# A transformer block over token pairs: the loop over pairs written out, ScalarE writing the high piece of q and k, and new engine orders

## The chip, the cores and the metric

The program runs on one core of a Trainium2 chip. Its time is what the device needs for one execution, in microseconds. One execution was also recorded by the hardware profiler, and its rows are what this text reads. In them PE is the matrix engine (its weight loads, PEld, overlap it), DVE is VectorE, ACT is ScalarE, POOL is GpSimd, and SP is the engine that issues all DMAs here.

## The reference

64 token kernels of a state-space model are computed first (64 tokens of width 512 for each of 64 batches), and joined with 77 text tokens to sequences of 141 tokens. Then comes one transformer block:

```
h = concat([ssm_kernel(A, B, x, log_dt), txt], axis=1)      # (64, 141, 512)
h = h + attention(layernorm(h))    # 32 query heads in 8 groups, head width 16, softmax over 141 keys
h = h + ffn(layernorm(h))          # 512 x 512, weights rounded to -s, 0, +s
```

## The kernel before

The first stage (`state_space_kernel`, the first 550 us or so) is not touched. The second, `blocks`, works through the 64 batches as 32 pairs. A pair's 282 rows are held as three tiles of 94 rows, or, transposed, as 282 columns. Numbers that go into a matmul are held in fp16 as two pieces, a high one (the value rounded) and a low one (what the rounding left).

Each engine executes its own list of steps, `ORDER[engine]`. A step is written `KIND.k.b@off`: kind, index, batch of the pair, and to which pair it belongs, counted from the current slot. So a slot works on up to seven pairs at once: `LOAD.0.0@4` loads the rows of the pair four slots ahead, `F.0.0@-2` is the last matmul of the pair two slots behind. The lists repeat every slot. `slots` lays out the slots of one engine: slots -4 to 3 and 28 to 33 are emitted as straight code, slots 4 to 27 as 12 turns of a hardware loop (`eng.Fori`) with two slots in its body. All five engines have this loop. In it, the values that waits compare with are computed from the loop's register.

The steps of one pair, in order:
- `LN1*`: first layer norm. DVE takes statistics and normalizes, ACT writes the high piece, POOL the low piece. `T1` transposes both pieces on PE; DVE copies them out.
- `QK.0` to `QK.4`: four matmul groups for q and one for k (L899, 12 matmuls each), into one of two banks `p_gen`. ACT adds the bias into an fp32 tile, `qk_f` in the profile (L1034). DVE casts that into the high piece in `qk_pieces` (step `QKP` of DVE, L1176) and POOL subtracts it and writes the low piece (step `QKP` of POOL, L1097).
- `SPILL` writes the pieces to DRAM, `QKLOAD` reads them back as stacks with the two pieces in different rows, which take part in one matmul.
- `S`: scores of which only the row maxima are taken (PE L962 and L959, DVE L1213), `MP`, `MT`: the maxima are split and transposed, `MMOVE` puts them into the stack by DMA.
- `E`: scores once more, transposed, with the maximum subtracted (PE L984, L989), and their exponentials on ACT (L1051).
- `PV*`: probabilities times v, and row sums (PE L1008 to L1019), `INV*` on DVE, `OUT*`: high piece on ACT (L1064), low piece on POOL (L1112).
- `Oa`, `O`: output matmul (L928), added on DVE to `h_again`, which `RELOAD` brings anew from DRAM and to which POOL adds the bias (`BO`, L1088).
- `LN2*`, `T2`, `F` (L938), `STORE`.

The two banks of `p_gen` are used in turn by T1, T2, QK, F, V, O and MT, in the order in which PE has them; a step waits until the bank's previous content was taken (`free_bank`). The tests that guard `qk_pieces` against being overwritten too early (the spill of two pairs before, the last use of its k columns) stand before the first DVE cast of a pair.

Of the kernel before, what the change touches and what calls it, by code (L numbers as in the profile page):

```python
# [632 lines left out]
def parse(text):  # L633

    steps = []
    for word in text.split():
# [9 lines left out]
    """),
    "PE": parse("""
        S.2.1@0 PV0.0.1@-1 Oa.2.0@-2 O.2.0@-2 E.15.1@-1 S.3.1@0 E.16.1@-1 V.0.0@1 E.17.1@-1 S.4.1@0 E.0.0@0 E.1.0@0 S.5.1@0
        PV1a.0.1@-1 E.2.0@0 S.6.1@0 E.3.0@0 PV1b.0.1@-1 E.4.0@0 PV1.0.1@-1 E.5.0@0 V.1.0@1 E.6.0@0 S.7.1@0 E.7.0@0 S.8.1@0
        T2.0.0@-2 E.8.0@0 E.9.0@0 T2.1.0@-2 E.10.0@0 F.0.0@-2 S.9.1@0 E.11.0@0 PV0a.0.0@0 F.1.0@-2 S.10.1@0 E.12.0@0 S.11.1@0  # L650
        E.13.0@0 T1.0.0@2 T1.1.0@2 PV0b.0.0@0 S.12.1@0 E.14.0@0 S.13.1@0 T2.2.0@-2 T1.2.0@2 E.15.0@0 S.0.0@1 E.16.0@0 PV0.0.0@0
        S.1.0@1 MT.0.1@0 E.17.0@0 QK.0.0@2 S.2.0@1 S.3.0@1 QK.1.0@2 E.0.1@0 S.4.0@1 E.1.1@0 S.5.0@1 QK.2.0@2 F.2.0@-2
        PV1a.0.0@0 S.6.0@1 S.7.0@1 PV1b.0.0@0 S.8.0@1 QK.3.0@2 S.9.0@1 PV1.0.0@0 E.2.1@0 S.10.0@1 E.3.1@0 QK.4.0@2 S.11.0@1
        E.4.1@0 Oa.0.0@-1 S.12.0@1 E.5.1@0 E.6.1@0 O.0.0@-1 S.13.0@1 E.7.1@0 E.8.1@0 Oa.1.0@-1 E.9.1@0 E.10.1@0 O.1.0@-1
        S.0.1@1 E.11.1@0 S.1.1@1 E.12.1@0 MT.0.0@1 PV0a.0.1@0 E.13.1@0 E.14.1@0 PV0b.0.1@0
    """),
    "ACT": parse("""
        LN2P.1.0@-2 E.5.0@0 E.6.0@0 E.7.0@0 E.8.0@0 E.9.0@0 E.10.0@0 E.11.0@0 LN1P.2.0@2 LN2P.2.0@-2 E.12.0@0 OUT1.0.1@-1
        E.13.0@0 E.14.0@0 E.15.0@0 E.16.0@0 E.17.0@0 QK.0.0@2 E.0.1@0 QK.1.0@2 E.1.1@0 QK.2.0@2 OUT0.0.0@0 XREM.0.0@2 QK.3.0@2
        E.2.1@0 E.3.1@0 QK.4.0@2 E.4.1@0 E.5.1@0 E.6.1@0 E.7.1@0 E.8.1@0 E.9.1@0 E.10.1@0 E.11.1@0 E.12.1@0 LN1P.0.0@3 E.13.1@0  # L660
        E.14.1@0 OUT1.0.0@0 E.15.1@0 LN1P.1.0@3 E.16.1@0 E.17.1@0 E.0.0@1 E.1.0@1 OUT0.0.1@0 E.2.0@1 E.3.0@1 LN2P.0.0@-1
        E.4.0@1
# [661 lines left out]
```

## Time and profile before

| | |
|---|---|
| three runs | 2402.58, 2415.48, 2416.18 us (median 2415.48) |
| the profiled execution | 2398.69 us, of which the profile's span is 2397.0 us |
| PE busy in the span | 2238.1 us (93%) |
| DVE, ACT, POOL busy | 1688.7 us (70%), 986.9 us (41%), 825.2 us (34%) |
| mean granted clock of PE | 0.974 |

The profiled execution is 16.8 us shorter than the median of the runs. The spans of matmuls in the profile are modelled at their ends, so a busy PE says that it had work, not that it ran at its peak. "issue" names time in which an engine waited for nothing that the profile shows.

### The profile page before, as it was taken

What the parts mean: (1) busy time and instruction counts of PE and PEld (TensorE: products, weight loads), DVE (VectorE), ACT (ScalarE), POOL (GpSimd) and SP (SyncE); (2) the same over time, 40 slices, a digit from 0 to 9 for tenths busy, and PEclk for the clock granted to TensorE, in tenths of its full rate; (3) what the DMA queues carried; (4) which work ended last, traced back from release to release, by engine and by line L of the source; (5) the groups of instructions that cost most, each with busy time, mean ns of one, the idle gap of its engine ahead of it and who ended that gap; (6) DMA issues with size and microseconds to landing.
All of it is one profiled execution on the core that took longest, in us unless ns stands there. A gap on an engine that the chain in (4) does not pass through costs nothing.

```text
span 2397.0 us, 61756 instructions
## 1 busy us (share of the span) xinstructions
PE 2238.1 (93%) x21792; PEld 1612.0 (67%) x21792; DVE 1688.7 (70%) x3704; ACT 986.9 (41%) x2026; POOL 825.2 (34%) x933
## 2 busy tenths in 40 slices
PE   6999999993899999999999999999999999999997
PEld 6999999992566665666565656666666666566654
DVE  5444444462788777878787877878788878788774
ACT  2333333331454444444443444444444444344441
POOL 6000000002234333444343434444444434344333
PEclk9999999996999999999999999999999999999999
DMA  3111001104455454444443444445454444444431
GB/s 99 32 27 31 21 14 31 31 18 82 71 76 85 75 88 74 80 72 72 72 87 57 88 72 73 78 78 85 82 91 73 72 72 87 65 79 73 75 54 33
DMA packets 119899, 157.33 MB, mean 66 GB/s; under 512 B 22480, under 2 KB 70736, under 8 KB 119568
## 3 DMA queue, kind: packets, MB, share of 16 engines
q1 hardware_dynamic: 119696, 154.24, 36.4%
q8 instruction: 174, 2.85, 0.5%
q14 instruction: 29, 0.24, 0.0%
HBM read 103.03 MB, written 49.97 MB: 64 GB/s over the span
## 4 chain that ended last, share of the span: by engine, by line
PE 69%; issue 3%; DVE 2%; DMA 2%; SPq 1%; POOL 0%; ACT 0%; DVEq 0%; ACTq 0%
PE p_gen L928 11%; PE p_gen L899 10%; PE p_gen L938 7%; PE p_scores_t L984 6%; PE p_scores L962 6%; PE p_attn_out L1008 6%; PE p_row_sums L1012 5%; PE p_gen L917 3%; PE p_gen L890 3%; PE p_row_sums L1017 3%; PE p_scores_t L989 3%; PE p_attn_out L1019 3%; PE p_scores L959 2%; DMA k_stack_max<-stack_scratch 2%; PE p_scores_t L991 1%
## 5 line engine op out<-in xcount | busy, mean ns | idle before, releaser
L1051 ACT ACTIVATE probs_t<-p_scores_t,f_exp 128x282 f32<-128x282 f32 (+1 forms) x1152 | 535.6, 494 | 748.5 <-PE p_scores_t L984 650.2
L1213 DVE TENSOR_REDUCE row_max<-p_scores 128x3 f32<-128x423 f32 (+1 forms) x896 | 493.2, 567 | 178.8 <-PE p_scores L962 101.4
L928 PE MATMUL p_gen<-wo_t,attn_out_t 128*94 128x512 f16 x1152 | 281.2, 386 | 0.0
L962 PE MATMUL p_scores<-k_stack_max,q_stack 96*128 96x141 f16 x2048 | 232.6, 228 | 49.1 <-issue 30.6
L984 PE MATMUL p_scores_t<-q_stack,k_stack_exp 96*128 96x282 f16 x1024 | 273.1, 289 | 3.7 <-ACT probs_t L1051 2.3
L899 PE MATMUL p_gen<-normed_t,wq_t 128*128 128x282 f16 x1920 | 262.6, 287 | 1.5 <-ACT qk_f L1034 0.8
L962 PEld LDWEIGHTS p_scores<-k_stack_max,q_stack 96*128 96x128 f16 x2048 | 158.3, 98 | 149.3 <-issue 59.4
L1097 POOL TENSOR_TENSOR qk_pieces<-qk_f,qk_pieces 128x282 f16<-128x282 f32 x160 | 113.4, 709 | 348.6 <-DVE qk_pieces L1176 348.6
L1080 POOL TENSOR_TENSOR normed_pieces<-h_rows,normed_pieces 94x512 f16<-94x512 f32 x96 | 111.1, 1159 | 328.9 <-ACT normed_pieces L1058 328.8
L899 PEld LDWEIGHTS p_gen<-normed_t,wq_t 128*128 128x128 f16 x1920 | 184.9, 98 | 44.8 <-issue 1.0
L928 PEld LDWEIGHTS p_gen<-wo_t,attn_out_t 128*94 128x94 f16 x1152 | 143.7, 125 | 90.8 <-issue 7.9
L1034 ACT ACTIVATE qk_f<-p_gen,bq,f_qkv 128x282 f32<-128x282 f32 x160 | 93.6, 585 | 235.7 <-PE p_gen L899 233.8
L938 PE MATMUL p_gen<-wf_t,normed_t 128*94 128x512 f16 x768 | 186.4, 387 | 2.1 <-DVE normed_t L1161 2.1
L1012 PE MATMUL p_row_sums<-probs_t,ones_half 128*32 128x282 f32 x2048 | 179.9, 404 | 5.0 <-issue 4.9
L1088 POOL TENSOR_TENSOR h_again<-h_again,bo 94x512 f32<-94x512 f32 x96 | 121.9, 1271 | 174.2 <-DMA h_again<-in_txt 174.2
L1008 PE MATMUL p_attn_out<-probs_t,v_pad 128*32 128x282 f32 x2048 | 178.7, 417 | 1.2 <-ACT probs_t L1051 1.2
L346 PE MATMUL s_pq<-step_krylov,step_t 128*128 128x129 f32 (+6 forms) x896 | 178.4, 293 | 0.0
L984 PEld LDWEIGHTS p_scores_t<-q_stack,k_stack_exp 96*128 96x128 f16 x1024 | 92.7, 98 | 93.2 <-ACT probs_t L1051 29.2
L345 PE MATMUL s_pa<-step_t,step_krylov 128*128 128x128 f32 x768 | 151.5, 280 | 0.0
L1235 DVE RECIPROCAL row_sum_inv<-p_row_sums 128x94 f32<-128x94 f32 x128 | 94.6, 739 | 74.5 <-PE p_attn_out L1019 74.4
L513 DVE COPY step_krylov<-s_pq 128x512 f32<-128x512 f32 x112 | 77.5, 692 | 96.7 <-PE s_pq L346 96.1
L203 POOL TENSOR_TENSOR a_raw<-a_raw,half_steps 128x512 f32<-128x512 f32 x16 | 16.8, 1048 | 371.8 <-DVE half_steps L371 371.2
(163 smaller groups left out, 4269.3 us busy)
## 6 DMA issues: line engine op xcount, KB each, us to landing
q_stack<-stack_scratch SPq DMA_DIRECT2D x128, 282.0 KB, 8.0
stack_scratch<-qk_pieces SPq DMA_DIRECT2D x32, 705.0 KB, 3.4
out_h<-h_after_attention SPq DMA_DIRECT2D x96, 160.0 KB
k_stack_max<-stack_scratch SPq DMA_DIRECT2D x128, 70.5 KB, 9.0
k_stack_exp<-stack_scratch SPq DMA_DIRECT2D x128, 70.5 KB, 11.7
kernel_tokens<-k_out SPq DMA_DIRECT2D x32, 256.0 KB, 3.7
h_rows<-kernel_tokens SPq DMA_DIRECT2D x32, 128.0 KB
h_rows<-in_txt SPq DMA_DIRECT2D x32, 128.0 KB
```

Source lines behind the costliest of these rows:

```text
L345: pe.matmul(pa[c][:, h, :], nx[c][:, h, 0:P], dt_[c][:, h, :], start=True, stop=True)
L346: ins = pe.matmul(pq[c][:, h, 0:P + n], dt_[c][:, h, :], nx[c][:, h, 0:P + n], start=True, stop=True)
L899: ins = pe.matmul(gen[bank_of(kind, k)][:, 0:2 * S], T.wq[:, lw, f, k, :], xt[1][:, lx, f, :], start=(n == 0), stop=(n == 3 * KB - 1))
L928: ins = pe.matmul(gen[bank_of("O", k)][0:TILE, :], ot[p.par][:, lo_, r, TILE * k:TILE * k + TILE], T.wo[:, lw, r, :], start=(r == 0 and n ...
L938: ins = pe.matmul(gen[bank_of(kind, k)][0:TILE, :], xt[2][:, lx, f, TILE * k:TILE * k + TILE], T.wf[:, f, :], start=(n == 0), stop=(n == 2 ...
L962: ins = pe.matmul(dst, lhs, ks[0:MROWS, g, S * b:S * b + S], start=True, stop=True)
L984: ins = pe.matmul(pst[k % 2][:, 0:2 * S], T.ks_exp[p.par][0:MROWS, g, S * b:S * b + P], T.qs[p.par][0:MROWS, g, c0:c0 + 2 * S], start=True ...
L1008: pe.matmul(pso[rows, 0:2 * S], T.v_pad[p.par][:, b, parity, rows], pt[b][:, 2 * q + parity, cols], start=(parity == 0), stop=False, skip_ ...
L1012: pe.matmul(psd[rows, 0:2 * S], T.ones_half[:, parity, :], pt[b][:, 2 * q + parity, cols], start=(parity == 0), stop=False, skip_group_che ...
L1051: act.activation(pt[b][0:rows, g, 2 * S * h:2 * S * h + 2 * S], pst[k % 2][0:rows, 0:2 * S], ACT.Exp, scale=T.f_exp[0:rows, 0:1]).then_inc ...
L1088: pool.tensor_tensor(hr[:, k, :], hr[:, k, :], T.bo[0:TILE], ALU.add).then_inc(bias_added[1], 1)
L1213: dve.tensor_reduce(mx[:].rearrange("p r g -> p (r g)")[:, j0:j0 + n], psc[k % 2][:, 0:S * n].rearrange("p (j t) -> p j t", j=n), AX.X, AL ...
```

## The change

Three things change.

1. `slots` emits every slot from -4 to 33 as straight code; no engine has a loop over pairs any more. All values that waits compare with are constants.
2. DVE's step `QKP` is gone. ACT's step `QK` now has two activations that both read the bank: the first writes the high piece in fp16 into `qk_pieces`, the second the fp32 tile, as before. The guards of `qk_pieces` move from DVE's step to ACT's step `QK.0`, ahead of the first activation. POOL's `QKP` waits for both activations.
3. All four lists of compute engines and SP's list are new. The slot begins at another point of the same cycle of work, and some steps have other neighbours.

```diff
         def slots(eng, emit):
-            turns = range((3 - REACH[0]) // 2, (PAIRS - REACH[1]) // 2)
-            for i in range(-REACH[1], 2 * turns.start):
-                emit(Pair(None, i))
-            with eng.Fori(turns.start, turns.stop) as turn:
-                emit(Pair(turn, 0))
-                emit(Pair(turn, 1))
-            for i in range(2 * turns.stop, PAIRS - REACH[0]):
+            for i in range(-REACH[1], PAIRS - REACH[0]):
                 emit(Pair(None, i))
...
                         if kind == "QK":
                             act.wait_ge(done["QK"], p.at(R + 1, k + 1))
+                            if k == 0 and not (p.turn is None and p.off < 2):
+                                act.wait_ge(spilled[p.par], p.half(16))
+                                act.sem_inc(q_gate, 1)
+                                act.wait_ge(e_done, p.at(2 * NEU, 2 - 3 * NEU))
+                                act.sem_inc(q_gate, 1)
+                                act.wait_ge(k_rem_ready, p.at(2, -2))
+                            src = gen[bank_of(kind, k)][:, 0:2 * S]
+                            if k < R:
+                                hi = qn[p.par][:, 0, 0:QC].rearrange("p (b r t) -> p b r t", b=2, r=R)[:, :, k, :]
+                                hi_src = src.rearrange("p (b t) -> p b t", b=2)
+                            else:
+                                hi, hi_src = qn[p.par][:, 0, QC:], src
+                            act.activation(hi, hi_src, ACT.Identity, bias=T.bq[:, k:k + 1], scale=T.f_qkv[:, 0:1]).then_inc(q_hi, 1)
                             if not (p.first() and k < 2):
-                                act.wait_ge(q_hi, p.at(R + 1, k - 1))
                                 act.wait_ge(q_lo, p.at(R + 1, k - 1))
...
                         elif kind == "QKP":
                             pool.wait_ge(q_hi, p.at(R + 1, k + 1))
+                            pool.wait_ge(taken["QK"], p.at(R + 1, k + 1))
...
-                        elif kind == "QKP":
-                            dve.wait_ge(taken["QK"], p.at(R + 1, k + 1))
...
-                            dve.tensor_copy(dst, y).then_inc(q_hi, 1)
```

The first `QKP` there is POOL's, the second is DVE's, which goes with its three guards. Of the lists, these are the parts of which the prediction speaks. A bar marks where a list ends and begins anew.

```
SP before:   SPILL.0.0@2 STORE.2.0@-2 MMOVE.0.0@1 QKLOAD.0.0@2 RELOAD.0.0@0 LOAD.0.0@4 STORE.0.0@-1 STORE.1.0@-1 MMOVE.0.1@1
SP after:    RELOAD.0.0@-1 STORE.0.0@-2 STORE.1.0@-2 SPILL.0.0@2 MMOVE.0.0@1 STORE.2.0@-2 QKLOAD.0.0@2 LOAD.0.0@4 MMOVE.0.1@1
PE before:   QK.2.0@2 F.2.0@-2 PV1a.0.0@0 S.6.0@1 S.7.0@1 PV1b.0.0@0 S.8.0@1 QK.3.0@2 S.9.0@1 PV1.0.0@0 E.2.1@0 S.10.0@1
             E.3.1@0 QK.4.0@2 S.11.0@1 E.4.1@0 Oa.0.0@-1
PE after:    QK.2.0@2 E.5.1@0 S.10.0@1 S.11.0@1 QK.3.0@2 S.12.0@1 E.6.1@0 S.13.0@1 QK.4.0@2 S.0.1@1 Oa.0.0@-1
POOL before: BO.0.0@0 OUT1.0.1@0 | BF.2.0@-2 QKP.0.0@2 OUT0.0.0@0 BO.1.0@-1 QKP.1.0@2 QKP.2.0@2 LN1.0.0@3 QKP.3.0@2 QKP.4.0@2
POOL after:  BF.2.0@-1 QKP.0.0@3 QKP.1.0@3 | QKP.2.0@2 OUT1.0.1@-1 BO.0.0@-1 QKP.3.0@2 LN1.0.0@3 QKP.4.0@2 BO.1.0@-1
```

## Rows read from the trace of the kernel before

**Rows 1.** The page, busy time of each engine in the span

```profile
PE 2238.1 (93%) x21792; PEld 1612.0 (67%) x21792; DVE 1688.7 (70%) x3704; ACT 986.9 (41%) x2026; POOL 825.2 (34%) x933
```

**Rows 2.** The page, the chain that ended last, shares by engine

```profile
PE 69%; issue 3%; DVE 2%; DMA 2%; SPq 1%; POOL 0%; ACT 0%; DVEq 0%; ACTq 0%
```

**Rows 3.** Waits of PE over the loop, 815:2155: us, times, longest us

```profile
PE p_scores L962 <- issue: 30.6, 11, 3.1
PE p_scores L959 <- issue: 13.9, 6, 2.7
PE p_row_sums L1012 <- issue: 4.0, 7, 0.8
PE p_gen L968 <- DVE row_max_pieces L1222: 0.3, 2, 0.2
```

**Rows 4.** Windows of one slot each: length, busy time by engine, PE clock, DMA

```profile
707.12:759.88 52.76, 52.74 (x551) 34.26 (x550) 44.37 (x97) 25.18 (x53) 23.57 (x28) 1.00 0.49 82
759.88:818.37 58.49, 55.88 (x552) 36.05 (x550) 44.65 (x97) 25.28 (x53) 23.58 (x28) 0.94 0.44 74
...
1043.47:1096.31 52.84, 52.76 (x551) 34.25 (x550) 44.33 (x97) 25.23 (x53) 22.76 (x25) 1.00 0.49 82
1096.31:1152.74 56.43, 53.45 (x551) 34.48 (x550) 44.29 (x97) 25.17 (x53) 24.38 (x30) 1.00 0.45 77
...
2103.11:2157.37 54.26, 53.39 (x551) 34.46 (x550) 44.24 (x97) 25.17 (x53) 23.58 (x28) 1.00 0.48 79
2157.37:2211.09 53.72, 52.81 (x551) 34.26 (x550) 44.47 (x97) 25.18 (x53) 23.57 (x28) 1.00 0.49 80
2211.09:2265.42 54.33, 53.43 (x551) 34.43 (x550) 41.11 (x87) 24.67 (x52) 21.55 (x26) 1.00 0.42 69
```

**Rows 5.** Windows of some 10 us right behind PE's waits, same columns

```profile
930.16:940.00 9.84, 9.84 (x73) 6.40 (x77) 6.83 (x18) 2.88 (x7) 2.01 (x2) 0.83 0.13 26
...
1263.65:1273.00 9.35, 9.35 (x57) 6.22 (x57) 5.37 (x10) 1.89 (x4) 1.15 (x1) 0.70 0.01 2
1289.92:1300.00 10.08, 9.92 (x118) 7.18 (x118) 7.74 (x16) 2.95 (x6) 3.12 (x3) 0.84 0.47 112
1380.66:1390.00 9.34, 9.34 (x64) 6.12 (x65) 6.37 (x16) 2.38 (x5) 1.65 (x2) 0.82 0.07 11
...
2041.53:2051.00 9.47, 9.47 (x57) 6.27 (x57) 5.31 (x9) 1.89 (x4) 1.15 (x1) 0.68 0.01 2
2068.01:2078.00 9.99, 9.99 (x119) 7.30 (x119) 7.09 (x16) 2.96 (x6) 3.14 (x3) 0.83 0.46 115
```

**Rows 6.** Window around one wait of the second kind, same columns

```profile
1170.00:1176.00 6.00, 3.27 (x40) 2.08 (x38) 2.38 (x5) 1.63 (x4) 2.15 (x2) 1.00 1.17 169
```

**Rows 7.** Waits of PE in straight code before the loop, 690:820

```profile
PE p_gen L890 <- issue: 2.6, 1, 2.6
```

**Rows 8.** The page, DMA queue of instructions: packets, MB, share

```profile
q14 instruction: 29, 0.24, 0.0%
```

**Rows 9.** Instruction queues in one turn of the loop, 1714:1823

```profile
q8 instruction: 11, 0.18, 0.7%
```

**Rows 10.** Groups over the loop, 815:2155: busy us, mean ns, idle before

```profile
L1097 POOL TENSOR_TENSOR qk_pieces<-qk_f,qk_pieces 128x282 f16<-128x282 f32 x120 | 84.8, 707 | 243.9 <-DVE qk_pieces L1176 243.9
L1034 ACT ACTIVATE qk_f<-p_gen,bq,f_qkv 128x282 f32<-128x282 f32 x120 | 70.2, 585 | 161.3 <-PE p_gen L899 161.3
...
L1112 POOL TENSOR_TENSOR attn_out_t<-attn_out_f,attn_out_t 128x282 f16<-128x282 f32 x96 | 66.5, 693 | 63.7 <-ACT attn_out_t L1064 63.7
...
L1176 DVE CAST qk_pieces<-qk_f 128x282 f16<-128x282 f32 x120 | 47.4, 395 | 12.0 <-PE p_scores_t L991 12.0
```

**Rows 11.** Timeline of PE in a slot: start us, us, operation

```profile
1027.32 1.61 PE L899 MATMUL p_gen<-normed_t,wq_t 128*128 128x282 f16 x12
1028.86 0.37 PE L959 MATMUL p_scores<-k_stack_max,q_stack 96*32 96x141 f16 x12
1029.16 0.30 PE L984 MATMUL p_scores_t<-q_stack,k_stack_exp 96*128 96x282 f16 x1
```

More of the change, by code:

```diff
@@ L656 @@
+        PV1a.0.1@0 E.2.0@1 PV1b.0.1@0 E.3.0@1 E.4.0@1 PV1.0.1@0 S.10.1@1
     """),
     "ACT": parse("""
[L658 to L661, printed above, removed]
@@ L663 @@
+        E.12.1@0
     """),
     "POOL": parse("""
[L665 to L667 removed]
+        QKP.2.0@2 OUT1.0.1@-1 BO.0.0@-1 QKP.3.0@2 LN1.0.0@3 QKP.4.0@2 BO.1.0@-1 OUT0.0.0@0 OUT1.0.0@0 KREM.0.0@1 BO.2.0@-1
+        LN2.0.0@-1 LN1P.0.0@3 LN2P.0.0@-1 LN1P.1.0@3 LN2P.1.0@-1 LN1P.2.0@3 BF.0.0@-1 LN2P.2.0@-1 BF.1.0@-1 OUT0.0.1@0
@@ L1030, in emit @@
                             act.wait_ge(done["QK"], p.at(R + 1, k + 1))
+                            if k == 0 and not (p.turn is None and p.off < 2):
[11 more added lines that the diff above has]
+                            act.activation(hi, hi_src, ACT.Identity, bias=T.bq[:, k:k + 1], scale=T.f_qkv[:, 0:1]).then_inc(q_hi, 1)
                             if not (p.first() and k < 2):
-                                act.wait_ge(q_hi, p.at(R + 1, k - 1))
                                 act.wait_ge(q_lo, p.at(R + 1, k - 1))
-                            act.activation(yq[k % 2 if p.par == 0 else (k + 1) % 2][:], gen[bank_of(kind, k)][:, 0:2 * S], ACT.Identity,
+                            act.activation(yq[k % 2 if p.par == 0 else (k + 1) % 2][:], src, ACT.Identity,
                                            bias=T.bq[:, k:k + 1], scale=T.f_qkv[:, 0:1]).then_inc(taken["QK"], 1)
@@ L1162, in emit @@
                                             gen16(kind, k)[:, 0:2 * KB * TILE].rearrange("p (l f t) -> p l f t", l=2, f=KB)).then_inc(taken[kind], 1)
-                        elif kind == "QKP":
-                            dve.wait_ge(taken["QK"], p.at(R + 1, k + 1))
-                            if k == 0 and not (p.turn is None and p.off < 2):
-                                dve.wait_ge(spilled[p.par], p.half(16))
-                                dve.wait_ge(e_done, p.at(2 * NEU, 2 - 3 * NEU))
-                                dve.wait_ge(k_rem_ready, p.at(2, -2))
-                            y = yq[k % 2 if p.par == 0 else (k + 1) % 2][:]
-                            if k < R:
-                                dst = qn[p.par][:, 0, 0:QC].rearrange("p (b r t) -> p b r t", b=2, r=R)[:, :, k, :]
-                                y = y.rearrange("p (b t) -> p b t", b=2)
-                            else:
-                                dst = qn[p.par][:, 0, QC:]
-                            dve.tensor_copy(dst, y).then_inc(q_hi, 1)
                         elif kind == "V":
```

40 lines of the change are left out of this document (20 added, 20 removed).

## The prediction

> **What bounds the kernel now.** I read the page first. PE is busy 93% of the span, no other engine more than 70% [rows 1], and the chain that ended last lies on PE for 69% of the span, with 3% of "issue" and no more than 2% of anything else [rows 2]. So the question is what ends PE's idle time in the 24 slots that the loop holds. The waits of PE over the loop answer it [rows 3]: 30.6 us in 11 waits ahead of L962, 13.9 us in 6 ahead of L959 and 4.0 us in 7 ahead of L1012, all "issue", and 0.3 us for DVE. PE waits for no other engine there. It is short of instructions, not of data.
>
> The eleven waits ahead of L962 are the loop's. Twelve turns have eleven ways back to the top, PE's list begins with three matmuls of L962 (`S.2.1@0`), and the waits, 2.8 us each, stand once per turn. The windows of single slots show the same: 52.84 us without such a wait, 56.43 with one [rows 4] (the windows from 1043.47 and 1096.31). The second kind, ahead of L959, comes in the middle of a turn. A window around one of them has the DMA engines full and PE busy 3.27 of 6 us [rows 6]. Such a wait is in the straight code before the loop too, 2.6 us at one place [rows 7]. It doesn't belong to the loop.
>
> **The loop written out.** Removed: eleven waits, 30.6 us, all on PE, with nothing beside them [rows 3].
>
> Behind four of the eleven, PE's granted clock is down to 0.83, 0.70, 0.82 and 0.68 in the next 9 to 10 us [rows 5] (the windows from 930.16, 1263.65, 1380.66 and 2041.53). The engine had stood for about 3 us just before, and of the two levels, 1.2 and 2.4 GHz, it ran at the lower for part of the window. The work lost is window times missing clock: 9.84 x 0.17 = 1.7, 9.35 x 0.30 = 2.8, 9.34 x 0.18 = 1.7, 9.47 x 0.32 = 3.0, together 9.2 us. It goes with the waits, since nothing else stops PE at those places. Sum: 39.8 us. The bound on the small side is 30.6 us, if the clock falls elsewhere instead.
>
> I check this with the slots that are straight code already, and do the same work. The 24 looped slots take from 818.37 to 2157.37, 1339.0 us, or 55.8 each [rows 4] (the end of its second window and the start of the one from 2157.37). The last slot of the loop, behind no way back, and the two straight ones behind it take 54.26, 53.72 and 54.33, mean 54.10. 24 such slots are 1298.5 us, 40.5 less. The two ways agree. The bounds come from the same rows: 24 slots at 52.84 us would be 71 us less. All four straight slots that do full work (52.76, 58.49, 53.72, 54.33) have a mean of 54.83, since one holds a wait of the second kind with a low clock behind it (0.94). 24 of those would be only 23 us less.
>
> What may come in: instruction transfers. One turn brings eleven packets of PE's size on q8 and none on q14 [rows 9]. The whole span has 29 on q14 [rows 8], so the other engines' loop bodies are not brought anew in each turn, and written out they must be. I take this at nothing: in the straight slots no engine but PE shows a wait for "issue", and DVE has 8.5 us to spare per slot (44.37 busy of 52.76) [rows 4]. If it isn't free, the nearest row is PE's own, 2.6 us per wait [rows 7]. One such wait on DVE in each slot could be hidden by the 8.5 us, or pass on to PE in part; I keep up to 1 us a slot, 24 us, for the range. Fewer instructions for the compared values are worth nothing that shows: a straight slot has 52.76, a looped one 52.84 [rows 4].
>
> The Trainium skill (Runtime: NRT & Kernel Launch, section Instruction fetch mechanics) says that instructions are fetched ahead in sequence and that this is hidden, but that a taken branch out of the pages at hand must wait for a fetch. Waits of 2.8 us at each way back agree. That crossing into the next block is hidden the trace contradicts: the 2.6 us wait in straight code [rows 7] is such a case, as far as the profile can name it. By the page alone all 44.5 us of the first two rows of [rows 3] would go, by the trace only the first. The same section has small buffers on the other engines, which bears on their new transfers; no run here shows a price for them.
>
> **The high piece on ACT.** DVE loses 5 casts per pair at 395 ns, 2.0 us a slot. ACT gains 5 activations; the new form reads the same bank and writes half the bytes, so I take the 585 ns of L1034, 2.9 us a slot [rows 10]. ACT goes from 25.2 to 28.1 busy of 52.8, DVE from 44.3 to 42.3 [rows 4]. Both lie beside PE, and PE waits for DVE 0.3 us in the whole loop [rows 3]: the relief is worth nothing. ACT's three guards wait for work of two pairs before (a spill, the `E` steps of the pair now at hand, which PE's list has ahead of `QK.0`), so they hold nothing; behind them in ACT's queue are exponentials for which PE would wait, and a guard that did hold would cost its length in each slot.
>
> A bank is held 0.585 us longer. Between `QK.0` and `QK.2`, which share one, PE does `QK.1`, three `S` and two `E`. A QK group takes 1.54 us from its start to the next operation's, an `S` of twelve matmuls 0.30 [rows 11]; the whole is some 2.3 us, ACT needs 1.17. Hidden. At the head, where a first pair's groups stand alone, the last piece comes one activation later and each of five can add at most 0.585, so 0 to 2.9 us; I take 1, since ACT's pair of activations is still shorter than a group.
>
> **The new lists.** PE has the same matmuls, so a slot can't fall below its 52.8 us. What can change is who keeps PE waiting. I counted two places where little room is left.
>
> First, `OUT1.0.1` on POOL stood ahead of `QKP.0`; now it stands behind `QKP.2`, and PE's `Oa.0` waits for it. From the end of `QK.2`, PE has two QK groups (3.1 us), three `S` of the short matmuls, one `S` and two `E` before `Oa.0`, some 4.4 us together. Against it stand two activations (1.17), POOL's 0.71 and 0.69, 2.6 us [rows 10], with hand-overs some 3.1. About 1.3 us remain.
>
> Second, `BO.0` waits for the reload, which now is issued behind `MMOVE.0.1`. In PE's list `MT.0.1` is some 16 us ahead of the end of `QK.2`, and the reload takes about 15 us from its first issue to the addition; the bank that O.0 holds is wanted by `MT.0.0`, 9 us after the end of `QK.2`. Room is some 3 us. Queued behind `BO.0` on POOL are `QKP.3` and `QKP.4`, and behind these the spill, which has some 15 us to spare. On SP, `SPILL` now stands behind three steps that wait for earlier events, so it is not held. I take the lists at 0, with +-5 us for head and tail, which no row of before can tell.
>
> **The sum.** 2398.7 - 30.6 - 9.2 + 1 = 2359.9 us for an execution like the profiled one. The median of the runs is 16.8 us above it. I put the same difference on the runs: 2415.5 - 38.8 = 2376.7, so 2377 us.
>
> **The rivals.**
>
> *The second kind of wait multiplies.* It sits in straight code, one in the four full straight slots, and the new code has other block boundaries against the DMA bursts. At the rate of those four slots the gain is 23 us (2392 on the runs' scale), and if every other slot had one at the 5.7 us that the slot of 58.49 took beyond 52.76, the 24 slots would need 24 x 54.1 + 12 x 5.7 = 1367 us, 28 more than now: 2443. For it: five of six waits before L959 are full ones, and three of these have a low clock behind them [rows 5] (two of them, from 1289.92 and 2068.01, at 0.84 and 0.83). Against it: 19 of 24 looped slots have none. I hold 5 to 30 us of gain for likelier than no gain at all.
>
> *Nearly all issue waits go.* If the second kind depends on the fetcher being behind after a way back, as its place in the turn may suggest, slots come near 52.84: up to 71 us, 2345. Between 50 and 71 us: 2345 to 2366. Against it stands the one before the loop [rows 7].
>
> *PE waits for POOL in each slot (slower).* The mechanism is `Oa.0` waiting for `OUT1.0.1` behind `QKP.2`. With 1.3 us of room, it decides once the low piece is late by more. To eat the 38.8 us in 32 pairs takes 1.2 us a slot beyond the room, and to be slower by 1% takes (38.8 + 24.2) / 32 = 2.0 us: `OUT1` 3.3 us late, 2440. For it: POOL's step now stands behind ACT's longer one. Against it: POOL idles 243.9 us ahead of QKP over the loop [rows 10] and is busy 23 us of a slot's 52.8 [rows 4].
>
> *The change does nothing.* If the eleven waits were a transfer of code that has to be made anyhow, they would reappear once a turn at other places: 2415. The straight slots at 54.1 us speak against it.
>
> **How the numbers follow.** The forecast, 30 to 50 us of gain (2366 to 2385), has 0.50; all issue waits gone 0.14; the second kind multiplied 0.24, three fifths of it still over 1% faster; nothing gained 0.06; POOL's wait or another one of the new lists 0.06. A measurement of this kernel can tell about 1% from no change, that is 24 us, since its three runs lie 13.6 us apart. Faster by over 1% (below 2391): 0.50 + 0.14 + 0.14 = 0.78. Within: 0.16. Slower: 0.06. The range goes from 2346, all slots clean, to 2402, which is the end of the straight-slot mix (2392) with 10 us of new waits for the other engines' instructions.
>
> **What would show it.** Right: no wait for issue ahead of the matmul that opens a slot; slots of 52.8 to 54.3 us with the same busy time; PE clock at 1.00 but for a few windows; DVE's share lower and ACT's higher without an effect on PE; more packets on q14. The high piece's activation at about 585 ns. Wrong: waits of PE for POOL (`attn_out_t`) ahead of L928, for DVE's `h_after_attention` ahead of L968, or "issue" on DVE and ACT; and full waits before PE's matmuls in more than one slot in four, each with a low clock behind.

## The result, and the profile after

Ten runs of the changed kernel have a median of 2375.69 us (2370.09 to 2383.94), ten of the kernel before on the same chip 2414.95 us (2395.99 to 2431.11). The ratio is 0.985, with a 95% interval from 0.982 to 0.988: some 39 us less. Of the two profiled executions, 2398.69 us before and 2373.75 us after, the difference is only 25.0 us. The new kernel's lies 2 us under its median, the old one's 16 us under its own.

The page of the changed kernel, its span, its busy times, two of its queues and its chain, to be held against [rows 1, 2, 8]:

```profile
span 2372.0 us, 55213 instructions
...
PE 2219.2 (94%) x21792; PEld 1609.1 (68%) x21792; DVE 1720.8 (73%) x3544; ACT 1060.3 (45%) x2186; POOL 830.7 (35%) x933
...
q8 instruction: 149, 2.44, 0.5%
q14 instruction: 71, 0.58, 0.1%
...
PE 68%; DVE 5%; issue 2%; DMA 1%; ACT 0%; SPq 0%; POOL 0%; DVEq 0%; ACTq 0%; POOLq 0%
```

DVE does 160 instructions less and is busy 32 us more. Its share of the chain rises from 2 to 5%. The waits of PE over the same 24 slots (us in all, times, longest us), to be held against [rows 3]:

```profile
PE p_gen L962 <- DVE h_after_attention L1193: 21.9, 24, 0.9
PE p_gen L884 <- issue: 7.6, 3, 2.8
PE p_row_sums L1006 <- issue: 3.0, 2, 1.6
PE p_scores L956 <- issue: 2.8, 2, 1.7
PE p_scores_t L978 <- issue: 1.6, 1, 1.6
PE p_attn_out L1002 <- issue: 1.6, 1, 1.6
PE p_attn_out L1013 <- issue: 0.5, 1, 0.5
PE p_gen L962 <- issue: 0.3, 1, 0.3
```

The eleven waits at the ways back (the points where the loop returns to the top of its body) are gone. Waits for "issue" come to 17.4 us, 11 of them, nearly what [rows 3] had besides the ways back (17.9). What is new is the first row: once in every slot PE waits 0.9 us for DVE. Windows of single slots, columns as in [rows 4], from one beginning of the longest run of output matmuls to the next:

```profile
1034.09:1091.09 57.00, 54.36 (x552) 35.26 (x550) 45.94 (x93) 27.51 (x58) 23.75 (x27) 0.97 0.46 76
1091.09:1144.63 53.54, 52.64 (x551) 34.38 (x550) 45.82 (x93) 27.52 (x58) 23.73 (x27) 1.00 0.47 80
...
1577.57:1637.37 59.80, 56.03 (x551) 36.16 (x550) 46.27 (x93) 27.51 (x58) 23.75 (x27) 0.94 0.43 72
```

The slot without a wait for issue, 53.54 us, is 0.7 us longer than its like in [rows 4], and DVE is busy 45.8 us in it, not 44.3. The balance over slots 4 to 27, taken at such beginnings: 1312.1 us after against 1339.0 before, 26.9 less. To slot 4 it takes 3.3 us less, behind slot 27 5.2 us more; together the 25.0 us. The 1312.1 are 24 x 53.55 = 1285.2, 17.4 of waits for issue, and 9.5 beside these waits. Of the 9.5, 6.8 are lower granted clock: it is at 1.2 GHz in three stretches behind waits, 13.7 us together.

Why PE waits for DVE is to be seen in the timeline of one such place (start, us, engine, line, operation):

```profile
1133.70 1.46 PE L922 MATMUL p_gen<-wo_t,attn_out_t 128*94 128x512 f16 x6
...
1133.99 1.26 POOL L1096 TENSOR_TENSOR h_again<-h_again,bo 94x512 f32<-94x512 f32 x1
...
1134.29 2.87 DVE L1158 TENSOR_SCALAR h_rows<-h_rows,ln_mean_var,ln_rstd 94x512 f32<-94x512 f32 x1
...
1135.21 1.35 POOL L1121 TENSOR_TENSOR attn_out_t<-attn_out_f,attn_out_t 128x282 f16<-128x282 f32 x2
...
1136.53 1.50 POOL L1115 TENSOR_TENSOR k_rem<-qk_pieces,group_mask 128x104 f16<-128x104 f16 x4
1137.09 0.73 DVE L1193 SCALAR_TENSOR_TENSOR h_after_attention<-p_gen,f_out,h_again 94x512 f32<-94x512 f32 x1
...
1137.97 0.44 PE L962 MATMUL p_gen<-ident,row_max_pieces 128*16 128x128 f16 x5 [0.90 <-DVE h_after_attention L1193]
```

DVE's list ends in `LN1Y.0.0@3 O.0.0@-1`. The normalization `LN1Y.0` begins 0.3 us after POOL's bias addition `BO.1` (1133.99) and ends at 1137.16, 0.6 us after POOL's two `OUT` steps, when POOL is already in the step `KREM` (L1115). These POOL steps follow one another without a gap. `O.0`, the evacuation of the bank that PE's `MT.0.0` wants, stands behind the normalization, though its matmuls (the first row) are done at 1135.16. All of `LN1Y` in slots 4 to 27 (ns: least, median, most):

```profile
L1158 DVE TENSOR_SCALAR h_rows<-h_rows,ln_mean_var,ln_rstd x72: 524/525/2892, 860.3 to 2123.2; 94x512 f32<-94x512 f32 x72
```

The median is 0.525 us, the longest 2.89, and 24 of the 72, one in each slot, are that long. In the kernel before, the longest of the 72 was 0.67 us. The other normalization, `LN2Y`, has grown too: a median of 0.63 us and a longest of 1.48, before 0.53 and 0.95. Per slot the two take 2.3 and 0.7 us more, and the casts that left DVE had taken 2.0. So DVE is busier than before.

The Trainium skill (SBUF — State Buffer, section Who interferes with whom) has DVE and GpSimd share one port pair under an exclusive lock, for a DVE instruction in a two-port mode, such as `tensor_scalar` can take: whoever issues first keeps the pair for its whole instruction, and the other blocks. The 2.87 us agree in part. The profile doesn't name the mode, and the normalization was held not by one POOL instruction but by several in a row.

### The profile page after: what moved, and what is told of

Read it like the earlier page. It is cut to its first block, busy times and chain, and to the rows that moved or that the text cites. A ratio compares the mean times of both kernels' runs of the same rounds, so it can differ in the third digit from the quotient of the medians.

```text
span 2372.0 us, 55213 instructions
## 1 busy us (share of the span) xinstructions
PE 2219.2 (94%) x21792; PEld 1609.1 (68%) x21792; DVE 1720.8 (73%) x3544; ACT 1060.3 (45%) x2186; POOL 830.7 (35%) x933
## 4 chain that ended last, share of the span: by engine, by line
PE 68%; DVE 5%; issue 2%; DMA 1%; ACT 0%; SPq 0%; POOL 0%; DVEq 0%; ACTq 0%; POOLq 0%
PE p_gen L893 10%; PE p_gen L922 8%; PE p_gen L932 7%; PE p_attn_out L1002 7%; PE p_scores L956 6%; PE p_scores_t L978 6%; PE p_row_sums L1006 5%; PE p_gen L911 4%; DVE h_rows L1158 4%; PE p_scores_t L983 3%; PE p_gen L884 3%; PE p_row_sums L1011 3%; PE p_attn_out L1013 3%; PE p_scores L953 2%; PE p_scores_t L985 1%
## 5 line engine op out<-in xcount | busy, mean ns | idle before, releaser
L1059 ACT ACTIVATE probs_t<-p_scores_t,f_exp 128x282 f32<-128x282 f32 (+1 forms) x1152 | 543.5, 495 | 650.2 <-PE p_scores_t L978 576.1
L922 PE MATMUL p_gen<-wo_t,attn_out_t 128*94 128x512 f16 x1152 | 275.3, 380 | 1.9 <-DVE h_after_attention L1198 0.9
L978 PE MATMUL p_scores_t<-q_stack,k_stack_exp 96*128 96x282 f16 x1024 | 253.4, 287 | 4.3 <-ACT probs_t L1059 2.0
L956 PE MATMUL p_scores<-k_stack_max,q_stack 96*128 96x141 f16 x2048 | 225.5, 228 | 22.9 <-DMA k_stack_max<-stack_scratch 14.2
L1084 POOL TENSOR_TENSOR ln_rstd<-ln_var_eps,minus_half 94x3 f32<-94x3 f32 x64 | 54.9, 858 | 447.3 <-DVE ln_var_eps L1149 447.3
L922 PEld LDWEIGHTS p_gen<-wo_t,attn_out_t 128*94 128x94 f16 x1152 | 134.4, 122 | 89.4 <-issue 2.7
L1006 PE MATMUL p_row_sums<-probs_t,ones_half 128*32 128x282 f32 x2048 | 170.1, 401 | 3.0 <-issue 3.0
L203 POOL TENSOR_TENSOR a_raw<-a_raw,half_steps 128x512 f32<-128x512 f32 x16 | 16.8, 1047 | 370.8 <-DVE half_steps L371 366.8
L1088 POOL TENSOR_TENSOR normed_pieces<-normed,normed_pieces 94x512 f16<-94x512 f32 x96 | 115.2, 1201 | 74.9 <-ACT normed_pieces L1066 74.9
L346 PEld LDWEIGHTS s_pq<-step_krylov,step_t 128*128 128x128 f32 x896 | 139.4, 195 | 0.0
```

Source lines behind the costliest of these rows:

```text
L346: ins = pe.matmul(pq[c][:, h, 0:P + n], dt_[c][:, h, :], nx[c][:, h, 0:P + n], start=True, stop=True)
L922: ins = pe.matmul(gen[bank_of("O", k)][0:TILE, :], ot[p.par][:, lo_, r, TILE * k:TILE * k + TILE], T.wo[:, lw, r, :], start=(r == 0 and n ...
L956: ins = pe.matmul(dst, lhs, ks[0:MROWS, g, S * b:S * b + S], start=True, stop=True)
L978: ins = pe.matmul(pst[k % 2][:, 0:2 * S], T.ks_exp[p.par][0:MROWS, g, S * b:S * b + P], T.qs[p.par][0:MROWS, g, c0:c0 + 2 * S], start=True ...
L1006: pe.matmul(psd[rows, 0:2 * S], T.ones_half[:, parity, :], pt[b][:, 2 * q + parity, cols], start=(parity == 0), stop=False, skip_group_che ...
L1059: act.activation(pt[b][0:rows, g, 2 * S * h:2 * S * h + 2 * S], pst[k % 2][0:rows, 0:2 * S], ACT.Exp, scale=T.f_exp[0:rows, 0:1]).then_inc ...
```

## The experiments

Each ran in rounds with the kernel before on the same chip; ratios are to that, with 95% intervals. The medians of the kernel before were 2405.02, 2405.09 and 2421.01 us in the three groups (experiments 1 to 4, 5 to 8, 9 to 11). The ratios are not quotients of these medians and can differ from them by some 0.5%. "Span" is that of the profiled execution, and a clean slot is one in which PE doesn't wait for issue.

### 1. The loop written out, nothing else

Edit to the kernel before:

```diff
-            turns = range((3 - REACH[0]) // 2, (PAIRS - REACH[1]) // 2)
...
+            for i in range(-REACH[1], PAIRS - REACH[0]):
                 emit(Pair(None, i))
```

> The kernel before with the loop over pairs written out and nothing else: old lists, the cast of q and k still on VectorE. Theory A (the gain of the change is the loop's alone; the new lists cost PE 0.9 us per slot, because VectorE's addition of O.0 stands behind a normalization that GpSimd blocks): the eleven waits of 2.8 us ahead of L962 go, and the low clock behind some of them, so a profiled span near 2357 us, about 15 us under the changed kernel's 2372, and a ratio of 0.980 to 0.985 to the kernel before. Rival B (the new lists and ScalarE's step carry part of the gain): a span of 2375 us or more and a ratio of 0.988 to 0.995. Rival C (waits for instructions in straight code multiply and eat what the loop gave): more than 30 us of issue waits on PE behind 815 us, span over 2385.

Measured: 2348.36 us, ratio 0.976 (0.972 to 0.979), span 2346.3. That is 56.7 us under the kernel before in medians and 50.7 in profiled executions, and clearly faster than the full change. It is 11 us under the span expected by theory A. Waits of PE over slots 4 to 27:

```profile
PE p_gen L884 <- issue: 7.1, 3, 2.7
PE p_scores L956 <- issue: 3.0, 2, 2.0
PE p_scores L953 <- issue: 2.8, 3, 1.1
PE p_attn_out L1013 <- issue: 1.9, 1, 1.9
PE p_row_sums L1006 <- issue: 1.4, 2, 1.0
PE p_gen L962 <- issue: 1.2, 1, 1.2
```

Again 17.4 us of issue, and no wait for another engine. A clean slot takes 52.77 us. So the whole gain is the loop's, and ScalarE's piece with the new lists costs 2372.0 - 2346.3 = 25.7 us: 20.5 in slots 4 to 27, of which 24 x (53.55 - 52.77) = 18.7 in the clean slots' length, and 6.8 behind slot 27, less 1.5 ahead of slot 4. No run has the new lists without ScalarE's piece, so the 25.7 belong to the two together.

### 2. ScalarE's high piece with the old lists

The changed kernel with the lists of the kernel before, DVE's five `QKP` steps taken out of them. Of its edit to the kernel before, besides the loop and ScalarE's step, this is DVE's list:

```diff
-        QKP.0.0@2 S.4.0@1 QKP.1.0@2 S.5.0@1 LN1S.0.0@3 LN1S.1.0@3 F.2.0@-2 S.6.0@1 S.7.0@1 LN1S.2.0@3 S.8.0@1 QKP.2.0@2
-        LN1.0.0@3 S.9.0@1 PV1.0.0@0 REC1.0.0@0 S.10.0@1 S.11.0@1 INV1.0.0@0 QKP.3.0@2 S.12.0@1 QKP.4.0@2 S.13.0@1 O.0.0@-1
+        S.4.0@1 S.5.0@1 LN1S.0.0@3 LN1S.1.0@3 F.2.0@-2 S.6.0@1 S.7.0@1 LN1S.2.0@3 S.8.0@1 
+        LN1.0.0@3 S.9.0@1 PV1.0.0@0 REC1.0.0@0 S.10.0@1 S.11.0@1 INV1.0.0@0 S.12.0@1 S.13.0@1 O.0.0@-1
```

> The changed kernel (straight code, ScalarE writes the high piece) with the lists of the kernel before, VectorE's QKP steps taken out. Against the run with the loop written out alone it differs in ScalarE's step only. Theory A: in the old lists PE does E.1.1 of the pair at hand two QK groups behind QK.0, and ScalarE's guard at QK.0 now waits for it, so the bank of QK.0 comes free late: some 1 us of wait per slot ahead of L893, a span 25 to 40 us above the straight-only run, near 2390. Rival B (ScalarE has room, the move is free in any list): within 5 us of the straight-only run. Rival D (VectorE's relief of 2 us per slot is worth something): 5 to 20 us below it.

Measured: 2386.68 us, ratio 0.991 (0.988 to 0.994), span 2387.7, 41 us over experiment 1. The first of PE's waits in the middle of the kernel:

```profile
PE p_gen L894 <- ACT qk_f L1043: 26.0, 25, 1.0
```

One wait of 1.0 us per slot, at the group of q whose bank ScalarE is late to empty. ScalarE's own waits say why it is late:

```profile
ACT qk_pieces L1039 <- PE p_scores_t L986: 117.9, 25, 5.5
```

Ahead of the first high piece of a pair it waits for PE's matmul L986, the last of `E.1.1`, 4.7 us a slot. In PE's old list `E.1.1` stands behind `QK.1`, in the new one ahead of `QK.0`. The wait is the guard of the k columns, which now stands in ScalarE's queue ahead of the emptying. The clean slot is 53.96 us. DVE is busy 1629.9 us here, 58 less than before: with the old lists the missing casts do relieve it. What that is worth can't be seen here beside the guard's wait. The guards that hold nothing with the new lists do hold with the old ones: the piece and the lists belong together.

### 3. The new lists and ScalarE's piece, with the loop

```diff
-            for i in range(-REACH[1], PAIRS - REACH[0]):
+            turns = range((3 - REACH[0]) // 2, (PAIRS - REACH[1]) // 2)
...
+            with eng.Fori(turns.start, turns.stop) as turn:
+                emit(Pair(turn, 0))
+                emit(Pair(turn, 1))
```

> The changed kernel with the loop of 12 turns of two slots put back; new lists and ScalarE's step stay. Theory A: eleven waits for issue of 2.6 to 3.1 us come back ahead of the list's first matmul (E.5.0), with low clock behind a few: span 2372 + 31 to 40 = 2403 to 2412, ratio to the kernel before 1.00 to 1.005, so that the change without the written-out loop is worth nothing or less. Rival B: the new lists keep a gain of their own, span 2385 to 2395, ratio 0.990 to 0.996.

Measured: 2547.58 us, ratio 1.058 (1.053 to 1.062), span 2549.1. The expectation missed by some 140 us. PE's first two waits:

```profile
PE p_scores_t L984 <- issue: 108.8, 10, 11.4
PE p_gen L890 <- issue: 24.2, 10, 2.7
```

The rows are of 790 to 2130 us, with ten of the eleven ways back. A way back costs 10.2 to 11.4 us here, 2.8 in [rows 3]. The second row is new too, one wait a turn; it is gone in experiment 10. Behind these waits the granted clock is low: its mean is 0.93 over the 24 slots, 0.99 in the changed kernel. The windows over one of them (columns as in [rows 4]) and one over a way back of the kernel before:

```profile
930.00:935.00 5.00, 4.92 (x49) 2.50 (x48) 3.16 (x9) 2.87 (x6) 3.48 (x4) 1.00 1.11 113
935.00:940.00 5.00, 0.00 (x0) 0.00 (x0) 1.18 (x2) 0.00 (x0) 0.83 (x1) 0.76 1.08 117
```

```profile
925.60:930.20 4.60, 1.48 (x20) 0.51 (x20) 1.82 (x4) 1.20 (x3) 3.02 (x6) 1.00 0.04 7
```

The second number from the end is the DMA share. PE stands with the DMA engines full in the one, with them nearly idle in the other. The transfers under way in the first are those of `QKLOAD`, by the DMA view of 930:946:

```profile
q_stack<-stack_scratch SPq DMA_DIRECT2D x1, 282.0 KB, 11.4
k_stack_exp<-stack_scratch SPq DMA_DIRECT2D x4, 70.5 KB, 11.2
k_stack_max<-stack_scratch SPq DMA_DIRECT2D x2, 70.5 KB, 10.5
```

The old lists happened to have their top in a lull of the DMAs, the new ones have it in the burst. The packets of PE's instruction queue q8 show what happens in between. In the 7.5 us from the beginning of this wait, 934.9:942.4, there is none, while the data queue takes 110.8% of 16 engines' time:

```profile
q1 hardware_dynamic: 1026, 0.89, 110.8%
```

Then, in 942.4:945.5, it comes:

```profile
q8 instruction: 1, 0.02, 2.9%
```

At each of the eleven ways back this packet starts 7.3 to 8.2 us after PE has stopped, and takes 1.3 to 1.6; at each of the eleven of the kernel before one starts after 0.1 to 0.4 us. So the instructions come late. That this is for the stack loads is what experiment 10 tests.

### 4. The evacuation ahead of the normalization

```diff
-        S.10.0@1 S.11.0@1 LN1.0.0@3 S.12.0@1 S.13.0@1 INV1.0.0@0 MP.0.0@1 S.0.1@1 S.1.1@1 LN1Y.0.0@3 O.0.0@-1
+        S.10.0@1 S.11.0@1 LN1.0.0@3 S.12.0@1 S.13.0@1 INV1.0.0@0 MP.0.0@1 S.0.1@1 S.1.1@1 O.0.0@-1 LN1Y.0.0@3
```

> The changed kernel with the last two steps of VectorE's list in the other order: the addition of O.0 ahead of LN1Y.0. Theory A (PE's 0.9 us per slot ahead of the transposition MT.0.0 is VectorE's addition held up by LN1Y.0, which takes 2.87 us instead of 0.53): the wait goes from all slots, 25 us, span near 2347 and ratio 0.973 to 0.977. Rival E (LN1Y.0, now later, meets GpSimd's next steps and holds up VectorE's row maxima): the wait for O.0 goes, but PE waits for row_max instead, 0.3 to 1 us a slot, span 2355 to 2372. Rival F (the bank is late because PE is, VectorE's order doesn't matter): no change, 2372.

Measured: 2348.99 us, ratio 0.975 (0.972 to 0.979), span 2350.2. The wait for DVE is gone and a clean slot has no idle PE left:

```profile
1139.49:1192.07 52.58, 52.58 (x553) 34.37 (x551) 44.40 (x92) 27.52 (x59) 23.78 (x27) 1.00 0.48 83
```

One swap of two neighbours gives 21.8 us. The slot is now 0.19 us shorter than experiment 1's 52.77; over 24 slots that would be 4.6 us. It doesn't show: waits for issue are 20.1 us against 17.4, the lower granted clock costs 11.9 us of the slots against 5.1, and the stretch behind slot 27 is 242.9 us long against 238.3. The two versions are equal within their intervals. `LN1Y.0` still takes up to 1.32 us at its new place, but PE waits for nothing that stands behind it.

### 5. The normalization moved into the next slot

```diff
-        S.2.1@0 LN2S.0.0@-2 MT.0.0@0 S.3.1@0 LN1Y.1.0@2 S.4.1@0 LN1Y.2.0@2 O.1.0@-2 S.5.1@0 LN2S.1.0@-2 S.6.1@0 PV0.0.1@-1
+        S.2.1@0 LN2S.0.0@-2 MT.0.0@0 S.3.1@0 LN1Y.0.0@2 LN1Y.1.0@2 S.4.1@0 LN1Y.2.0@2 O.1.0@-2 S.5.1@0 LN2S.1.0@-2 S.6.1@0 PV0.0.1@-1
...
-        S.10.0@1 S.11.0@1 LN1.0.0@3 S.12.0@1 S.13.0@1 INV1.0.0@0 MP.0.0@1 S.0.1@1 S.1.1@1 LN1Y.0.0@3 O.0.0@-1
+        S.10.0@1 S.11.0@1 LN1.0.0@3 S.12.0@1 S.13.0@1 INV1.0.0@0 MP.0.0@1 S.0.1@1 S.1.1@1 O.0.0@-1
```

> The changed kernel with VectorE's step LN1Y.0 moved behind MT.0.0 and S.3.1, directly ahead of LN1Y.1. Theory A: as with the two steps exchanged, PE's wait of 0.9 us per slot ahead of MT.0.0 goes (25 us, span near 2347), and since the step no longer stands among GpSimd's back-to-back steps it takes 0.53 us again. Rival E: it meets other steps of GpSimd there (row still over 1 us in the mean) and ScalarE's LN1P.0, which waits for it with exponentials behind, makes PE wait for probs_t: 2355 us or more.

Measured: 2360.62 us, ratio 0.982 (0.979 to 0.986), span 2358.1. No `LN1Y` is over 0.96 us (0.53 was expected), no wait for DVE is left, and the clean slot is 52.81. The head, the stretch ahead of slot 4, is longer: slot 3 begins at 767.6 us, 6 us later than in the changed kernel and 8 later than in experiment 4. The first pairs, which nothing hides, get their normalization later; that this is the reason is argued from the order, not shown. What the slots gain, the head takes back in part.

### 6. Short POOL steps beside the normalization

The order stays. `BO.1` adds the bias to 8 of 512 columns, and `OUT0.0.0` and `OUT1.0.0` make 4 of 141 columns of their low pieces; the rest of these tiles stays as it was.

```diff
-                            pool.tensor_tensor(hr[:, k, :], hr[:, k, :], T.bo[0:TILE], ALU.add).then_inc(bias_added[1], 1)
+                            n = 8 if k == 1 else D
+                            pool.tensor_tensor(hr[:, k, 0:n], hr[:, k, 0:n], T.bo[0:TILE, 0:n], ALU.add).then_inc(bias_added[1], 1)
...
+                            n = 4 if b == 0 and p.off > 1 else S
```

> The changed kernel, in which GpSimd adds the bias of BO.1 to 8 of 512 columns only and makes the low pieces of the first batch's attention output (OUT0.0.0, OUT1.0.0) for 4 of 141 columns only (from the third pair on); the other values of these tiles are left as they were. All waits and signals stay. Theory A (LN1Y.0 takes 2.87 us because these GpSimd steps run at the same time and lock VectorE out): LN1Y.0 is back at 0.53 us, PE's 0.9 us per slot ahead of MT.0.0 is gone, span near 2347. Rival F (LN1Y.0 waits for something else, or the addition of O.0 is late for another reason): LN1Y.0 stays near 2.9 us, or it falls and PE's wait stays.

Measured: 2354.61 us, ratio 0.980 (0.974 to 0.985), span 2349.7. `LN1Y` once more, and one of the long ones beside POOL's `KREM`:

```profile
L1160 DVE TENSOR_SCALAR h_rows<-h_rows,ln_mean_var,ln_rstd x72: 524/534/1783, 860.7 to 2101.0; 94x512 f32<-94x512 f32 x72
```

```profile
971.77 1.78 DVE L1160 TENSOR_SCALAR h_rows<-h_rows,ln_mean_var,ln_rstd 94x512 f32<-94x512 f32 x1
971.95 1.32 POOL L1116 TENSOR_TENSOR k_rem<-qk_pieces,group_mask 128x104 f16<-128x104 f16 x4
```

The longest is 1.78 us, not the 0.53 that was expected. It now stands beside the four instructions of `KREM`, which were left whole, and ends 0.28 us after the last of them. PE doesn't wait for DVE in the 24 slots any more, and the clean slot is 52.58 as in experiment 4. Nothing was changed on DVE, so it was POOL's steps that held it: shorter steps, a shorter hold.

### 7. Small loads of the rows

`LOAD` and `RELOAD` move 64 of 512 columns from the third pair on.

```diff
+                            n = D if p.off < 2 else 64
...
-                                sp.dma_start(dst, src).then_inc(h_loaded, 16)
+                                sp.dma_start(dst[:, :, 0:n], src[:, :, 0:n]).then_inc(h_loaded, 16)
...
-                                sp.dma_start(dst, src).then_inc(h_reloaded, 16)
+                                sp.dma_start(dst[:, :, 0:n], src[:, :, 0:n]).then_inc(h_reloaded, 16)
```

> The changed kernel, in which LOAD and RELOAD bring 64 of 512 columns of each row from the third pair on, with the same number of DMAs and rows; the other columns stay those of earlier pairs. Theory G (PE's waits for issue in straight code are instruction packets that come late because the DMA engines are full of these loads): the waits for issue on PE over the middle slots, 17 us in eleven waits now, fall below 4 us, and the low clock behind them goes, span near 2350. Rival H (they have to do with the crossing itself, whatever the DMA engines do): they stay at 12 to 20 us, span 2365 to 2375.

Measured: 2368.69 us, ratio 0.986 (0.982 to 0.990), span 2367.2. PE's waits for issue stay at some 16 us over the slots (17.4 in the changed kernel). The first two of its waits between 600 and 2300 us:

```profile
PE p_gen L964 <- DVE h_after_attention L1195: 25.8, 28, 0.9
PE p_gen L886 <- issue: 7.5, 3, 3.5
```

So with these lists it is not the loads of the rows that the instruction transfers queue behind.

### 8. A loop with four slots in its body

Edit to the kernel before; the waits' values are worked out for four slots a turn.

```diff
+            with eng.Fori(1, 1 + turns) as turn:
+                for j in range(4):
+                    emit(Pair(turn, j))
```

> The kernel before with a loop of six turns of four slots in place of twelve turns of two; lists and steps as before. Theory A (each way back costs PE 2.8 us and sometimes a low clock): five ways back in place of eleven, so 6 x 2.8 = 17 us less and some 5 us of clock, span near 2375, ratio 0.990 to 0.993; the waits ahead of L962 are five. Rival I (the waits are instruction transfers that come once in so many instructions): their number and sum stay near eleven and 30 us, ratio 1.00.

Measured: 2439.76 us, ratio 1.017 (1.013 to 1.020), span 2430.5. Half as many ways back, and slower: the expectation missed by 55 us of span. PE's own cost 3.2 us each (the second row; 2.8 was expected), but ahead of it stands something new. The last row is from ScalarE's waits:

```profile
PE p_scores_t L984 <- ACT probs_t L1051: 50.6, 10, 10.3
PE p_scores L962 <- issue: 16.1, 5, 3.5
```

```profile
ACT normed_pieces L1058 <- issue: 52.1, 5, 10.9
```

ScalarE stands five times, 10.4 us each, and PE behind it. q14, the queue of the other engines' instructions, carries 126 packets, not the 29 of [rows 8]: with two slots in the body they were not fetched anew in each turn, with four they are. All five of ScalarE's stands fall into stretches with a DMA share of 1.12 or 1.13. In each a packet of q14 starts 7.2 to 8.4 us after ScalarE has stopped, and ScalarE goes on 2.5 to 3.0 us after that start.

### 9. Small stack loads

The changed kernel, `QKLOAD` moving an eighth of the q columns and a sixth of the k columns from the third pair on.

```diff
+                            full = p.turn is None and p.off < 2
+                            nq, nk = (QC, 2 * S) if full else (QC // 8, 2 * S // 6)
...
+                                sp.dma_start(T.qs[p.par][rows, :, 0:nq], src[j % 2, :, :, 0:nq]).then_inc(stacked[p.par], 16)
```

> The changed kernel, in which QKLOAD brings an eighth of the q columns and a sixth of the k columns of the stacks from the third pair on, with the same DMAs and rows; the other columns stay as they were. The run with small LOAD and RELOAD left PE's waits for issue in straight code as they were, and all of them still stood in stretches in which the stack loads filled the DMA engines. Theory G2 (an instruction packet waits behind the stack loads): the waits for issue over the middle slots fall from 17 us to under 5 us, and the low clock with them; span near 2350. Rival H (the crossing itself costs it, whatever the DMA engines do): 12 to 20 us, span 2365 to 2375.

Measured: 2340.65 us, ratio 0.968 (0.962 to 0.973), span 2337.1. All that PE waits for over slots 4 to 27 is one row:

```profile
PE p_gen L964 <- DVE h_after_attention L1195: 22.1, 24, 0.9
```

Not one wait for issue is left, though PE's queue brings as many instruction packets as before (149). So the waits in straight code hang on the stack loads, and late instruction transfers, as in experiment 3, are the reading that fits. With them goes the lower clock: the granted clock is 1.00 over the 24 slots. These slots take 1285.5 us, 26.5 less than in the changed kernel, where 17.4 + 9.5 = 26.9 were to be had; the rest of the 34.9 us that the span loses lies outside them.

### 10. The same with the loop

Experiment 3 with the small stack loads.

> The changed kernel with its loop put back and the same small QKLOAD. With full stack loads the way back cost PE 10.2 to 11.4 us in each turn, in a stretch where the DMA engines were full; in the kernel before it costs 2.8 us, with the DMA engines nearly idle. Theory G2 (the code at the top is fetched by DMA and queues behind the stack loads): the wait falls to 2.5 to 4 us a turn, the ten or so waits from 109 us to 30 to 40 us, span 2549 - 75 = 2475 or less. Rival J (the new body or its top makes the way back dear by itself): it stays over 9 us a turn and the span over 2530.

Measured: 2377.51 us, ratio 0.982 (0.976 to 0.988), span 2378.8, 170 us under experiment 3.

```profile
PE p_scores_t L986 <- issue: 23.3, 11, 2.4
```

Each way back costs 1.9 to 2.4 us, at the same place of the same lists at which it cost 10.2 to 11.4. What makes a way back dear is the state of the DMA engines when it comes. Against experiment 9 the loop costs 41.7 us of span: 39.1 in the 24 slots, of which 23.3 are this row and most of the rest, some 15, lower granted clock.

### 11. The loop of four with small loads of the rows

Experiment 8 with the loads of experiment 7.

> The kernel with six turns of four slots, in which LOAD and RELOAD bring 64 of 512 columns of each row inside the loop. With full loads ScalarE waited 10.1 to 10.9 us for issue at each of its five ways back, while reloads and stack loads filled the DMA engines, and PE waited for it. Theory G2: ScalarE's code fetch queues behind these loads, so with small ones its wait falls to 3 to 6 us (the stack loads just before still stand in the way), and the span by some 25 us to 2405. Rival K (a way back of ScalarE costs 10 us by itself): unchanged waits, span 2425 to 2435.

Measured: 2423.18 us, ratio 1.006 (1.002 to 1.009), span 2417.4.

```profile
ACT normed_pieces L1060 <- issue: 53.5, 5, 11.1
```

ScalarE's stands don't change, so it is not the loads of the rows that they queue behind. The DMA share in them is still 1.02 to 1.10, and the packets of q14 start 7.1 to 8.7 us after ScalarE has stopped, so most of the stand is a transfer that starts late. Which loads hold it is open: the loop of four with small stack loads was not tried. The loads of the rows do bear on PE here: its seven waits ahead of the first transposition (L890) came to 11.8 us in experiment 8, and the five that are left (L892) come to 3.3.

## Why the prediction was right

The time, the sign and the range held: 2376.7 was worked out for the runs, 2375.7 came. Some of that is two errors of opposite sign.

**The ways back: right, and too small.** All eleven waits went. For the loop alone I had 30.6 + 9.2 = 39.8 us. Experiment 1 has 50.7, of which 1339.0 - 1291.6 = 47.4 in slots 4 to 27 and 3.3 outside. The 47.4 are the 30.6 of the ways back, 10.3 of clock, 0.8 of other waits, 1.7 of shorter clean slots (52.84 and 52.77), and some 4 us that neither a wait nor the clock accounts for. The check by straight slots gave 40.5, since the three straight ones took 54.1 us each; in experiment 1 the 24 slots took 53.8. The bounds, 23 and 71, held.

**The lower clock: right in kind and size.** It went behind the ways back. In the 24 slots it cost 15.4 us before and 5.1 in experiment 1, 10.3 less, where 9.2 were taken. It was still seen behind some of the other waits, as [rows 5] had it behind two of the second kind. With these gone too (experiment 9) the granted clock is 1.00 throughout the 24 slots.

**The second kind of wait doesn't multiply: right.** 17.4 us in 11 waits against 17.9 in 13. I had no cause for it, only its rate in straight slots. Experiments 7 and 9 give one for these lists: not the loads of the rows, but the burst of the stack loads, whichever instructions PE then needs.

**Other engines' instruction transfers at nothing: right.** q14 goes from 29 to 71 packets, DVE shows 0.2 us of issue over slots 4 to 27, ACT and POOL none. It isn't a rule for those engines: experiment 8 has ScalarE standing 10.4 us. In the straight code of this kernel their instructions come in time; behind the way back of a body of four slots they did not.

**The high piece on ScalarE: right in price, and in worth as far as shown.** Groups over the middle of the changed kernel (busy us, mean ns, idle before):

```profile
L1038 ACT ACTIVATE qk_pieces<-p_gen,bq,f_qkv 128x282 f16<-128x282 f32 x125 | 73.5, 588 | 41.7 <-PE p_gen L893 41.7
...
L1042 ACT ACTIVATE qk_f<-p_gen,bq,f_qkv 128x282 f32<-128x282 f32 x125 | 72.5, 580 | 0.0
```

588 ns, where 585 was taken. PE never waits for it with the new lists. No run with it has a slot shorter by more than the 0.19 us of experiment 4. But DVE was not relieved either: busy 44.4 us in the slot of experiment 4 and 45.8 in that of the changed kernel, where 42.3 was worked out, since the normalizations take longer in the new order. The sign "DVE's share lower" failed (70% before, 73% after). That the guards hold nothing I had argued from events long past; experiment 2 shows that it depends on the list, since there the same guards cost 1.0 us a slot. I had not tied that sentence to the lists.

**The new lists at 0: the step that failed.** "I take the lists at 0, with +-5 us for head and tail": with the piece they cost 25.7 us in the profiled executions, 20.5 of it in the 24 slots. Both places I had counted held. In slots 4 to 27 `Oa.0` waits for nothing, nor does `BO.0` for the reload. The loss is where the second of them ends: at the bank of `O.0` that `MT.0.0` wants. I had followed it back to `BO.0` and the reload, and not to what stands ahead of `O.0` on DVE. Even then `LN1Y.0`, with the 0.53 us of the kernel before, would have fitted: begun at 1134.29, it would have been over before the matmuls of `O.0` were (1135.16). What the rows of before could not tell is that it takes 2.87 us beside POOL's steps at this place. Experiment 6 shows that POOL's steps hold it, experiments 4 and 5 that PE's wait comes from its place ahead of `O.0`. Of the list of signs, the wait for `h_after_attention` was there; of the rivals, POOL was the engine that held PE up in each slot, through DVE's step and not through its own, and with 0.9 us a slot, where 1.2 would have eaten the gain.

**The sum.** For the profiled execution 2359.9 us were worked out and 2373.75 measured: 10.9 more from the loop, 25.7 lost to the lists and the piece, against the 1 us I had for them (2359.9 - 10.9 + 24.7 = 2373.7). On the runs' scale the error vanishes, since I added the 16.8 us that the profiled execution of before lies under its median, and the changed kernel's lies only 2 us under. That part was luck, and so was it that the 10.9 us missed of the loop's gain made up for part of the 24.7 missed of the lists' cost. The kernel before is the one with the wide scatter, 35 us between ten runs against 14; that its ways back meet the DMAs differently from run to run would fit, but wasn't tested.

Experiments 1 and 4 are both faster than the changed kernel: 0.976 and 0.975 of the kernel before, where the changed one has 0.985.

## What to carry to other kernels

The price of a loop's way back depends on whether the DMA engines are full when the list's top comes: here 2 to 4 us in a lull, over 10 in a burst. So look at the DMA share at the top of the list before you count, and again when the order is changed; and count each engine's way back, not only PE's. When steps are reordered, follow each bank back through what is queued ahead of the step that frees it, and price those neighbours by what the other engine does beside them in the new order, not by their time in the old one. A bundle is worth taking apart: here one part gave all of the gain, and the others took half of it back in the profiled executions (25.7 of 50.7 us).
